# Pre-LN attention and FFN block on one core: in odd rounds, the key, query and probability copies come in front of the last exponentials, and the reciprocals behind them

## The chip, the cores and the metric

The kernel runs on one core of one Trainium2 chip. The metric is the device time of one execution in microseconds, as a median of several runs. The engines are TensorE (PE in the rows, its weight loads apart as PEld), VectorE (DVE), ScalarE (ACT), GpSimd (POOL) and SyncE (SP), which here issues the transfers to and from HBM.

## The reference

`x` is 32 sequences of 256 rows of 128 features; attention has 16 heads of 64, the FFN 512 hidden units. Row `i` may look at keys `j < i + 64`.

```python
    x = x + _L0_attn_ref(_layernorm(x, axis=-1), ...)
    x = x + _L0_ffn_ref(_layernorm(x, axis=-1), ...)

def _L0_attn_ref(x, W1, b1, W2, b2, Wg, bg, Wo, bo):
        h = jax.nn.silu(x @ W1.T + b1) @ W2.T + b2
        qkv = h @ Wg.T + bg
...
        dots = jnp.einsum('bhid,bhjd->bhij', q, k) * HEAD_DIM ** (-0.5)
        mask = j >= i + WINDOW
        dots = jnp.where(mask, -jnp.inf, dots)
        attn = jax.nn.softmax(dots, axis=-1)
        out = jnp.einsum('bhij,bhjd->bhid', attn, v)
        return out @ Wo.T + bo

def _L0_ffn_ref(x, w1, b1, w2, b2):
        h = jax.nn.gelu(jnp.einsum('bse,eh->bsh', x, w1) + b1, approximate=False)
        return jnp.einsum('bsh,he->bse', h, w2) + b2
```

## The kernel before

The 32 sequences are worked off in 16 groups of two (`GROUP` = 512 rows), and each group in 8 rounds `u` = 0 to 7 (the functions named `unit`), one for each pair of heads. Groups 1 to 14 run in a hardware loop on each engine; group 0 and group 15 are written out apart, since they leave work out at the ends. The FFN of all groups follows behind group 15. Matmul operands are split into a high and a low part (`q_hi`, `q_lo`), so each product is three matmuls (`split_product`, lines 214 to 216).

No scheduler orders the work: each engine runs its own list in the order in which `unit` writes it, and the engines are held together by semaphores. What one round of one pair does:

- TensorE: the scores of both sequences (line 650), for which the round's queries and keys must be split (`q_ready`, `k_ready`) and the score banks must be free. These banks hold the transposed probabilities of the pair before, and are free when both copies of them are done (`pt_ready`: ScalarE copies the first head's, VectorE the second head's). In odd rounds then the weighted values of two earlier pairs (line 683, 32 matmuls). Then the key product and the query product of the next pair, the transposes of the previous pair's probabilities (lines 660 and 664; they need GpSimd's scaling, `norm_done`), in even rounds two output projections (`out_projection`; they need `o_ready` of the pair), and last the tasks of the table `TASKS`: a block of value rows (`v`), or a step of the next group (`tx`, `m1`, `m2`) or of the previous one (`ty`). The product `m2` in round 6 needs `s_ready`.
- VectorE: row minima of the negated scores (line 1136), reciprocals of the row sums (line 1145), the low parts of keys and queries (line 1107), the second head's copy of the transposed probabilities (lines 1188 and 1191).
- ScalarE: the exponentials with their row sums (line 907, four for each sequence, two of them for each head), the high parts of keys (line 898) and queries (line 917), the first head's copy of the transposed probabilities (line 937), the attention output with its bias (`o_f`, `values_out`), value rows (line 923).
- GpSimd: the scaling of the probabilities by the reciprocals (`normalise`, lines 408 and 413; the second sequence's scaling begins with line 408), and in odd rounds twice the split of the attention output (`values_parts`, lines 420 and 423), one ahead of the second sequence's scaling and one behind it. In round 6 the split of the next group's activation (`silu_parts`, lines 438 and 440) stands at the head of its list.

The even rounds' `unit` on ScalarE already puts keys, queries and one copy in front of the second sequence's exponentials; the odd rounds' does all four exponentials of the second sequence first. The `inv_ready` count, which the reciprocals raise, is what `normalise` waits for.

Of the kernel before, what the change touches and what calls it, by code (L numbers as in the profile page):

```python
# [83 lines left out]
def preln_block(nc, x, w1t, w2t, wgt, wot, fw1, fw2, biases, out):  # L84
    ctx = ExitStack()
    with ctx:
# [197 lines left out]
        def tasks_before(it, u, first, last):  # L284

            return [None, None] if first and u == 0 else (tasks(it, u - 1, first, last) if u else tasks(
                it - 1, PAIRS - 1, False, False))
# [608 lines left out]
        def _(act):  # L896
# [3 lines left out]
            def exponentials(g, s, heads=(0, 1)):  # L900

                for hd in heads:
                    act.wait_ge(min_done, g * 2 + hd + 1)
                    for i in range(2):
                        n = 2 * hd + i
                        a = probs[:, s % 4, PROBS_OFF[hd][i]:PROBS_OFF[hd][i] + KEYS[i]]
                        last = act.activation(a, a, ACT.Exp, bias=row_min[:, s % 4, n:n + 1], scale=-1.0,  # L907
                                              accum_out=row_sum[:, s % 4, n:n + 1])
                if hd == 1:
                    last.then_inc(exp_done, 1)  # L910
# [24 lines left out]
            def probs_t_out(g, b, p):  # L935
                act.wait_ge(t_done, g * 2 + 1)
                act.copy(probs_t[:, p % 2, 0, slice(*PT_COPIED[b])], s_ps[b][0][:, slice(*T_SPAN[b])]).then_inc(pt_ready[0], 1)  # L937
# [47 lines left out]
            def unit(it, u, first, last):  # L985
                n = it * PAIRS + u
                task = tasks_before(it, u, first, last)[1]
                if task:
                    evacuate(task)
                if u == Y_AT and not first:  # L990
                    projection_out(it - 1)
                if first and u == 0:
                    evacuate(("k", it, 1))
                    evacuate(("q", it, 1))
                exponentials(n * 2, 2 * u)
                if u % 2:
                    if not (first and u == 1):
                        values_out(n - 3, (u - 3) % PAIRS, first, ring[0])
                    exponentials(n * 2 + 1, 2 * u + 1)
                if not (last and u == PAIRS - 1 or first and u == 0):  # L1000
                    evacuate(("k", *pair_after(it, u)))
                    evacuate(("q", *pair_after(it, u)))
                if last and u == PAIRS - 1:
                    f_xnt_out(1, 1)
                if u % 2 == 0:
                    exponentials(n * 2 + 1, 2 * u + 1, (0,))
                if not (first and u == 0):
                    probs_t_out(n * 2 - 2, 0, u - 1)
                if u % 2 == 0:
                    exponentials(n * 2 + 1, 2 * u + 1, (1,))  # L1010
                if not (first and u == 0):
                    probs_t_out(n * 2 - 1, 1, u - 1)
                if u % 2 and not (first and u == 1):
                    values_out(n - 2, (u - 2) % PAIRS, first, pv_ps)
                task = tasks(it, u, first, last)[0]
                if task:
                    evacuate(task)
# [51 lines left out]
            n = GROUPS * SLOTS  # L1069
# [32 lines left out]
        def _(dve):  # L1102
# [40 lines left out]
            def reciprocals(g, s):  # L1143
                dve.wait_ge(exp_done, g + 1)
                dve.reciprocal(inv_sum[:, s % 4, :], row_sum[:, s % 4, :]).then_inc(inv_ready, 1)  # L1145
# [85 lines left out]
            def unit(it, u, first, last):  # L1231
                n = it * PAIRS + u
                odd_task = None if u % 2 else tasks_before(it, u, first, last)[0]
                if odd_task and odd_task[0] != "v":
                    evacuate(odd_task)
                row_maxima(n * 2, 2 * u, first)
                if first and u == 0:
                    dve.wait_ge(wq_scaled, 2)
                    wqk_high(*QK_PIECES[1]).then_inc(wqk_hi_ready, 1)
                even_task = tasks_before(it, u, first, last)[1]  # L1240
                if even_task and even_task[0] != "v":
                    evacuate(even_task)
                row_maxima(n * 2 + 1, 2 * u + 1, first)
                if first and u == 0:
                    evacuate(("k", it, 1))
                    evacuate(("q", it, 1))
                reciprocals(n * 2, 2 * u)
                following = 0 if last else it + 1
                if u == MOMENTS_AT:
                    if first:  # L1250
                        dve.wait_ge(x_1_in, 16)
                    if last:
                        dve.wait_ge(x1_ready, 2)
                    moments(following, it + 1, stats_done, mv_ready)
                if u == NORMAL_AT:
                    normal_x(following, it + 1, rstd_ready, xn_ready)
                    if first:
                        dve.wait_ge(x_rest_in, 16)
                if first and u == PAIRS - 2:
                    dve.wait_ge(x_tail_in, 16)  # L1260
                if u == F_MOMENTS_AT[0] and last:
                    moments(1, 0, f_stats, f_mv)
                if u == F_MOMENTS_AT[1] and last:
                    dve.wait_ge(f_xn, 1)
                    moments(2, 1, f_stats, f_mv)
                if u == F_NORMAL_AT and last:
                    normal_x(1, 0, f_rstd, f_xn)
                if u == SILU_AT and not last:
                    silu(it + 1)
                if u % 2:  # L1270
                    reciprocals(n * 2 + 1, 2 * u + 1)
                if first and u == 0:
                    for i in range(V_FIRST):
                        dve.wait_ge(v_done, i + 1)
                        dve.tensor_copy(v[:, i, 0:512], FIRST_V_PS[i][:, :]).then_inc(v_first, 1)
                    wqk_high(*QK_PIECES[2]).then_inc(wqk_hi_ready, 1)
                elif not (last and u == PAIRS - 1):
                    evacuate(("k", *pair_after(it, u)))
                    evacuate(("q", *pair_after(it, u)))
                if not (first and u == 0):  # L1280
                    for b in range(2):
                        probs_t_out(n * 2 - 2 + b, b, u - 1)
                        if last and u == PAIRS - 1 and b == 0:
                            f_xnt_out(1, 1)
                if u % 2 == 0:
                    reciprocals(n * 2 + 1, 2 * u + 1)

            def group(it, first=False, last=False):
                for u in range(PAIRS):
# [85 lines left out]
            n = GROUPS * SLOTS  # L1375
# [57 lines left out]
```

## Time and profile before

| what | value |
|---|---|
| median of 3 runs | 1188.73 us (1188.67 to 1190.14) |
| the profiled execution's own time | 1190.74 us |
| its span, first to last instruction | 1189.0 us |
| TensorE busy | 1151.9 us, 97% |
| TensorE weight loads busy | 950.5 us, 80% |
| ScalarE busy | 1014.4 us, 85% |
| VectorE busy | 905.1 us, 76% |
| GpSimd busy | 857.2 us, 72% |
| mean granted TensorE clock | 0.994 |

The busy time of TensorE counts pipelined matmuls whose ends are modelled, so a short gap between two matmuls can be wider than the idle time shows. Attention takes the span up to about 1080 us, the FFN the rest.

### The profile page before, as it was taken

The numbers are of one execution on the slowest core, as the hardware profiler recorded it, in microseconds if no ns is written. First come the engines' busy times: TensorE is split into PE (matmuls) and PEld (weight loads), VectorE is DVE, ScalarE is ACT, GpSimd is POOL, SyncE is SP. The second block draws the span as 40 slices with busy tenths as digits, with TensorE's granted clock in tenths as the row PEclk, the third lists the DMA queues.
The fourth block names the chain that finished last, engine by engine and source line by source line (L and its number), as shares of the span: only waits on it lengthen the run. The fifth ranks groups of instructions, "written<-read, shape, count | busy, mean of one in ns | idle before, by whom it ended". The sixth has DMA issues, their size and how long they took to land. (4 is left out here: it accounts for less than half of the span.)

```text
span 1189.0 us, 32942 instructions
## 1 busy us (share of the span) xinstructions
PE 1151.9 (97%) x9553; PEld 950.5 (80%) x9553; DVE 905.1 (76%) x3532; ACT 1014.4 (85%) x3073; POOL 857.2 (72%) x1694
## 2 busy tenths in 40 slices
PE   7999999999999999999999999999999999999998
PEld 6778787878888888878888888888788887877887
DVE  8767777777777777777777777877777777786996
ACT  6778888898888888888888888888888888978997
POOL 6787777868787777778687877788786878774220
PEclk9899999999999999999999999999999999999999
DMA  5100000000000000000000000000000000000112
GB/s 183 54 2 2 1 1 0 0 0 0 0 0 0 0 0 0 0 0 0 0 0 0 0 0 0 0 0 0 0 0 0 0 0 1 1 2 1 45 35 62
DMA packets 13122, 11.58 MB, mean 10 GB/s; under 512 B 672, under 2 KB 10400, under 8 KB 13088
## 3 DMA queue, kind: packets, MB, share of 16 engines
q1 hardware_dynamic: 13088, 11.16, 3.2%
q8 instruction: 17, 0.28, 0.1%
q14 instruction: 17, 0.14, 0.0%
HBM read 6.96 MB, written 4.19 MB: 9 GB/s over the span
## 5 line engine op out<-in xcount | busy, mean ns | idle before, releaser
L907 ACT ACTIVATE work<-work,row_min 128x192 f32<-128x192 f32 (+1 forms) x1024 | 481.9, 476 | 129.6 <-DVE row_min L1136 129.6
L413 POOL TENSOR_SCALAR work<-work,inv_sum 128x256 f32<-128x256 f32 (+2 forms) x1024 | 436.8, 440 | 134.8 <-DVE inv_sum L1145 132.8
L1136 DVE CUSTOM_DVE_ANT_0 work<-bank,mask 128x192 f32<-128x192 f32 (+1 forms) x512 | 169.4, 387 | 92.0 <-PE bank L650 86.0
L683 PE MATMUL bank<-work,v 128*64 128x256 f32 (+1 forms) x2048 | 208.1, 356 | 0.0
L664 PE MATMUL bank<-ident,work 128*128 128x128 f32 x1536 | 204.1, 273 | 0.8 <-DVE row_min L1136 0.8
L907 ACT ACTIVATION_READ_ACCUMULATOR work<-work,row_min 128x1 f32 x1024 | 197.3, 193 | 0.0
L664 PEld LDWEIGHTS bank<-ident,work 128*128 128x128 f32 x1536 | 180.0, 141 | 16.3 <-issue 1.4
L650 PE MATMUL bank<-k_hi,q_hi 64*128 64x192 f32 (+1 forms) x1024 | 166.7, 311 | 22.0 <-DVE work L1188 21.1
L683 PEld LDWEIGHTS bank<-work,v 128*64 128x64 f32 x2048 | 141.5, 137 | 53.4 <-issue 0.7
L423 POOL TENSOR_TENSOR o_lo<-o_f,o_hi 128x512 fp32r<-128x512 f32 x128 | 165.2, 1291 | 10.7
L1136 DVE CUSTOM_DVE_ANT_0 work<-bank,mask_turned 128x192 f32<-128x192 f32 (+1 forms) x512 | 168.7, 386 | 0.0
L650 PE MATMUL bank<-k_lo,q_hi 64*128 64x192 f32 (+1 forms) x1024 | 150.6, 276 | 0.0
L650 PE MATMUL bank<-k_hi,q_lo 64*128 64x192 f32 (+1 forms) x1024 | 150.2, 275 | 0.0
L650 PEld LDWEIGHTS bank<-k_hi,q_hi 64*128 64x128 f32 x1024 | 105.0, 187 | 51.0 <-issue 33.9
L1145 DVE RECIPROCAL inv_sum<-row_sum 128x4 f32<-128x4 f32 x256 | 45.2, 176 | 118.3 <-ACT work L907 112.0
L408 POOL TENSOR_SCALAR work<-work,inv_sum 64x64 f32<-64x64 f32 x256 | 80.0, 312 | 71.9 <-DVE inv_sum L1145 69.1
L1188 DVE COPY work<-bank 128x384 f32<-128x384 f32 x256 | 129.7, 547 | 1.8 <-PE bank L664 1.8
L1107 DVE SCALAR_TENSOR_TENSOR k_lo<-bank,bias,k_hi 128x512 fp32r<-128x512 f32 (+1 forms) x129 | 95.8, 743 | 43.4 <-ACT k_hi L898 43.4
L214 PE MATMUL bank<-both_hi,w_hi 128*128 128x512 f32 (+1 forms) x271 | 117.8, 435 | 0.7 <-issue 0.7
L937 ACT COPY work<-bank 128x384 f32<-128x384 f32 x256 | 113.7, 472 | 0.9 <-PE bank L664 0.9
L650 PEld LDWEIGHTS bank<-k_lo,q_hi 64*128 64x128 f32 x1024 | 105.8, 188 | 0.0
L650 PEld LDWEIGHTS bank<-k_hi,q_lo 64*128 64x128 f32 x1024 | 105.4, 188 | 0.0
(151 smaller groups left out, 2519.8 us busy)
## 6 DMA issues: line engine op xcount, KB each, us to landing
out<-x_all SPq DMA_DIRECT2D x15, 256.0 KB, 2.3
x_all<-in_wgt SPq DMA_DIRECT2D x2, 448.0 KB, 4.3
x_all<-in_wgt SPq DMA_DIRECT2D x2, 256.0 KB, 4.1
late_raw<-in_wot SPq DMA_DIRECT2D x1, 512.0 KB, 6.2
late_raw<-in_fw SPq DMA_DIRECT2D x2, 256.0 KB, 6.8
x_all<-in_x SPq DMA_DIRECT2D x2, 128.0 KB, 2.5
x_all<-in_x SPq DMA_DIRECT2D x1, 256.0 KB, 6.1
out<-x_all SPq DMA_DIRECT2D x2, 128.0 KB, 1.9
```

The costliest lines, as they stand in the source:

```text
L214: eng.matmul(out_ap, w[0], a[0], start=first, stop=False)
L408: pool.tensor_scalar(probs[0:WINDOW, s % 4 - 1, inner], probs[0:WINDOW, s % 4, inner], scale[0:WINDOW], 1.0, ALU.mult, ALU.mult)
L413: last = pool.tensor_scalar(a, a, scale, 1.0, ALU.mult, ALU.mult)
L423: pool.tensor_tensor(o_lo[:, p % 2, :], o_f32[:, :], o_hi[:, p % 2, :].bitcast(F32), ALU.subtract).then_inc(o_ready, 1)
L650: last = pe.matmul(dst, q[head, queries], own, start=n == 0, stop=n == 2)
L664: last = pe.transpose(s_ps[b][hd][:, to:to + P], own[:, at:at + P], ident[:, :])
L683: last = pe.matmul(dst, v[:, 2 * b + j, head:head + HEAD_DIM], src, start=j == 0, stop=j == 1)
L907: last = act.activation(a, a, ACT.Exp, bias=row_min[:, s % 4, n:n + 1], scale=-1.0, accum_out=row_sum[:, s % 4, n:n + 1])
L937: act.copy(probs_t[:, p % 2, 0, slice(*PT_COPIED[b])], s_ps[b][0][:, slice(*T_SPAN[b])]).then_inc(pt_ready[0], 1)
L1107: return dve.scalar_tensor_tensor(out=dst, in0=src, scalar=bias[:, col:col + 1] if isinstance(col, int) else col, in1=hi.bitcast(F32), op0 ...
L1136: last = dve.tensor_tensor_reduce(out=probs[:, s % 4, PROBS_OFF[hd][i]:PROBS_OFF[hd][i] + KEYS[i]], in0=s_ps[s % 2][hd][:, M_OFF[i]:M_OFF[ ...
L1188: last = dve.tensor_copy(probs_t[:, p % 2, 1, slice(*PT_COPIED[b])], s_ps[b][1][:, slice(*T_SPAN[b])])
```

## The change

Two functions change, both in what an odd round does.

On ScalarE an odd round did the second sequence's exponentials of both heads, then the next keys' and queries' high parts, then both copies of transposed probabilities. Now it does the second sequence's exponentials of the first head alone, then keys, queries and both copies, and then the exponentials of the second head. On VectorE the second sequence's reciprocals, which stood ahead of the low parts in odd rounds, now stand behind the copies of the transposed probabilities, where the even rounds have them. Even rounds, TensorE, GpSimd and the transfers are as they were.

```diff
@@ scalar: unit
                 if u % 2:
                     if not (first and u == 1):
                         values_out(n - 3, (u - 3) % PAIRS, first, ring[0])
-                    exponentials(n * 2 + 1, 2 * u + 1)
+                    exponentials(n * 2 + 1, 2 * u + 1, (0,))
                 if not (last and u == PAIRS - 1 or first and u == 0):
                     evacuate(("k", *pair_after(it, u)))
                     evacuate(("q", *pair_after(it, u)))
...
                 if not (first and u == 0):
                     probs_t_out(n * 2 - 1, 1, u - 1)
+                if u % 2:
+                    exponentials(n * 2 + 1, 2 * u + 1, (1,))
                 if u % 2 and not (first and u == 1):
                     values_out(n - 2, (u - 2) % PAIRS, first, pv_ps)
@@ vector: unit
-                if u % 2:
-                    reciprocals(n * 2 + 1, 2 * u + 1)
...
-                if u % 2 == 0:
-                    reciprocals(n * 2 + 1, 2 * u + 1)
+                reciprocals(n * 2 + 1, 2 * u + 1)
```

ScalarE in an odd round of group 0, with the semaphores each instruction waits for; rows with `-` stand there before, rows with `+` now:

```order
 L907 ACTIVATE work,row_sum<-work,row_min 128x192 [waits min_done]
 L907 ACTIVATE work,row_sum<-work,row_min 128x256
-L907 ACTIVATE work,row_sum<-work,row_min 128x192 [waits min_done]
-L907 ACTIVATE work,row_sum<-work,row_min 128x256
-L898 ACTIVATE k_hi<-bank,bias 128x512 [waits k_done]
-L917 ACTIVATE q_hi<-bank,bias_q 128x512 [waits q_done]
-L937 COPY work<-bank 128x384 [waits t_done] x2
+L898 ACTIVATE k_hi<-bank,bias 128x512 [waits k_done]
+L917 ACTIVATE q_hi<-bank,bias_q 128x512 [waits q_done]
+L937 COPY work<-bank 128x384 [waits t_done] x2
+L907 ACTIVATE work,row_sum<-work,row_min 128x192 [waits min_done]
+L907 ACTIVATE work,row_sum<-work,row_min 128x256
 L898 ACTIVATE o_f<-bank,bias 128x512 [waits o_ready,pv_done]
```

The second head's two exponentials went from the front of `k_hi` to the front of `o_f`, past four instructions.

VectorE in round 1 of a group in the loop, before, from the first sequence's reciprocals on; `work` is the tile of the probabilities, and the last row is the next round's first row minimum:

```order
L1145 RECIPROCAL inv_sum<-row_sum 128x4
L1124 TENSOR_SCALAR xn<-x_all,mean_var,rstd 128x128 x4
L1145 RECIPROCAL inv_sum<-row_sum 128x4
L1154 REGISTER_ALU
L1107 SCALAR_TENSOR_TENSOR k_lo<-bank,bias,k_hi 128x512
L1107 SCALAR_TENSOR_TENSOR q_lo<-bank,bias_q,q_hi 128x512
L1187 ISA
L1188 COPY work<-bank 128x384
L1187 ISA
L1188 COPY work<-bank 128x384
L1191 TENSOR_TENSOR work<-bank,own_half 128x2x128
...
L1136 ISA work,row_min<-bank,mask 128x192
```

And now (every line number of this engine is two higher):

```order
L1147 RECIPROCAL inv_sum<-row_sum 128x4
L1126 TENSOR_SCALAR xn<-x_all,mean_var,rstd 128x128 x4
L1156 REGISTER_ALU
L1109 SCALAR_TENSOR_TENSOR k_lo<-bank,bias,k_hi 128x512
L1109 SCALAR_TENSOR_TENSOR q_lo<-bank,bias_q,q_hi 128x512
L1189 ISA
L1190 COPY work<-bank 128x384
L1189 ISA
L1190 COPY work<-bank 128x384
L1193 TENSOR_TENSOR work<-bank,own_half 128x2x128
L1147 RECIPROCAL inv_sum<-row_sum 128x4
...
L1138 ISA work,row_min<-bank,mask 128x192
```

The second reciprocal went behind five instructions that do work, and stands right in front of the next round's row minima.

## Rows read from the trace of the kernel before

**Rows 1.** Waits from 75 to 1065 us: total us, times, longest

```profile
PE bank L650 <- DVE work L1188: 19.4, 61, 0.6
```

**Rows 2.** Timeline of an odd round, ScalarE: start us, us, what

```profile
313.15 0.47 ACT L907 ACTIVATE work<-work,row_min 128x192 f32<-128x192 f32 x1
...
314.08 0.69 ACT L898 ACTIVATE k_hi<-bank,bias 128x512 fp32r<-128x512 f32 x1
...
314.65 0.70 ACT L917 ACTIVATE q_hi<-bank,bias_q 128x512 fp32r<-128x512 f32 x1
```

**Rows 3.** The same round, VectorE

```profile
314.81 0.75 DVE L1107 SCALAR_TENSOR_TENSOR k_lo<-bank,bias,k_hi 128x512 fp32r<-128x512 f32 x1 [0.40 <-ACT k_hi L898]
...
315.48 0.74 DVE L1107 SCALAR_TENSOR_TENSOR q_lo<-bank,bias_q,q_hi 128x512 fp32r<-128x512 f32 x1
...
316.13 1.01 DVE L1188 COPY work<-bank 128x384 f32<-128x384 f32 x2
...
317.06 0.41 DVE L1191 TENSOR_TENSOR work<-bank,own_half 128x256 f32<-128x256 f32 x1
```

**Rows 4.** The same round, TensorE, up to the next round's scores

```profile
313.17 0.39 PE L216 MATMUL bank<-both_hi,w_lo 128*128 128x512 f32 x1
...
313.87 0.39 PE L216 MATMUL bank<-both_hi,w_lo 128*128 128x512 f32 x1
...
315.61 0.19 PEld L214 LDWEIGHTS bank<-w_hi,both_hi 128*128 128x128 f32 x1 [0.18 <-DVE k_lo L1107]
...
316.83 0.36 PE L650 MATMUL bank<-k_hi,q_hi 64*128 64x192 f32 x2 [0.25 <-DVE work L1188]
```

**Rows 5.** Timeline of the first round of group 0, where ScalarE is idle

```profile
17.62 0.40 PE L216 MATMUL bank<-both_hi,w_lo 128*128 128x512 f32 x1
...
18.06 0.69 ACT L898 ACTIVATE k_hi<-bank,bias 128x512 fp32r<-128x512 f32 x1 [2.04 <-PE bank L216]
```

**Rows 6.** Timeline, end of the even round ahead: second sequence's reciprocals and scaling

```profile
307.89 0.18 DVE L1145 RECIPROCAL inv_sum<-row_sum 128x4 f32<-128x4 f32 x1
...
308.29 0.31 POOL L408 TENSOR_SCALAR work<-work,inv_sum 64x64 f32<-64x64 f32 x1 [1.67 <-DVE inv_sum L1145]
```

**Rows 7.** Timeline, GpSimd behind the odd round, and TensorE's second output projection

```profile
316.12 0.31 POOL L408 TENSOR_SCALAR work<-work,inv_sum 64x64 f32<-64x64 f32 x1
...
318.99 1.30 POOL L423 TENSOR_TENSOR o_lo<-o_f,o_hi 128x512 fp32r<-128x512 f32 x1
...
321.90 0.19 PEld L214 LDWEIGHTS bank<-o_hi,w_hi 128*128 128x128 f32 x1
```

**Rows 8.** Timeline from round 5 into round 6: the way to product m2

```profile
332.91 0.31 POOL L408 TENSOR_SCALAR work<-work,inv_sum 64x64 f32<-64x64 f32 x1
...
333.50 0.41 DVE L1191 TENSOR_TENSOR work<-bank,own_half 128x256 f32<-128x256 f32 x1
...
337.74 1.30 POOL L440 TENSOR_TENSOR s_lo<-z,s_hi 128x512 fp32r<-128x512 f32 x1
...
339.86 0.19 PEld L214 LDWEIGHTS bank<-s_hi,w_hi 128*128 128x128 f32 x1
```

**Rows 9.** Timeline of round 7: last query matmul and its high part

```profile
346.93 0.28 PE L216 MATMUL bank<-both_hi,w_lo 128*128 128x256 f32 x1
...
347.55 0.67 ACT L917 ACTIVATE q_hi<-bank,bias_q 128x512 fp32r<-128x512 f32 x1
```

**Rows 10.** Timeline behind group 15: output projection that waits for GpSimd

```profile
1076.09 1.26 POOL L423 TENSOR_TENSOR o_lo<-o_f,o_hi 128x512 fp32r<-128x512 f32 x1
...
1077.40 0.50 PE L214 MATMUL bank<-o_hi,w_hi 128*128 128x512 f32 x1 [1.23 <-POOL o_lo L423]
```

**Rows 11.** Timeline of rounds 3 and 5: GpSimd's four scalings of the first sequence

```profile
312.46 1.73 POOL L413 TENSOR_SCALAR work<-work,inv_sum 128x192 f32<-128x192 f32 x4 [1.98 <-DVE inv_sum L1145]
...
328.73 0.66 DVE L1183 SCALAR_TENSOR_TENSOR z<-e,z 128x512 f32<-128x512 f32 x1
...
329.01 1.98 POOL L413 TENSOR_SCALAR work<-work,inv_sum 128x192 f32<-128x192 f32 x4 [2.32 <-DVE inv_sum L1145]
```

## The prediction

> **What bounds the kernel now.** I read the table of busy time first: TensorE is busy nearly all the time, so only a wait of TensorE is worth anything. The list of waits comes next. In groups 1 to 14 one wait stands out: the scores of line 650 wait for VectorE's copy of the second head's transposed probabilities, 61 times and 19.4 us, or 0.32 us each time [rows 1]. There are four odd rounds in each of 14 groups, 56 in all, and in the timeline this wait stands behind odd rounds only. So the place is the end of an odd round.
>
> The timeline of one odd round (round 3) shows why. TensorE starts the last key matmul at 313.17 and the last query matmul at 313.87 [rows 4], but ScalarE takes `k_hi` at 314.08 only, since the second sequence's exponentials are in front of it; `q_hi` follows at 314.65 [rows 2]. From there everything is a chain without a gap: `k_lo` at 314.81, `q_lo` at 315.48, the copies from 316.13 [rows 3]. The next round's scores start at 316.83, 0.70 us behind the start of the copies [rows 3, 4]. TensorE lost 0.18 us ahead of the value rows, waiting for `k_lo`, and 0.25 us ahead of the scores [rows 4], together 0.43 us.
>
> **What the change removes.** ScalarE reaches `k_hi` two exponentials earlier: the second head's first one stands at 313.15 [rows 2], so `k_hi` could start there, 0.93 us earlier, were the product done. It isn't. How soon ScalarE can follow a product shows where it is idle: the last key matmul started at 17.62 and `k_hi` at 18.06 [rows 5], 0.44 us later. So `k_hi` moves to 313.17 + 0.44 = 313.61, a gain of 0.47, and `q_hi`, which needs the query product, to 313.87 + 0.44 = 314.31, a gain of 0.34. VectorE: `k_lo` starts 0.73 behind `k_hi` [rows 2, 3], so 314.34, and leaves room for `q_lo` 0.67 later [rows 3], at 315.01. `q_lo` also needs `q_hi`, which takes 0.70 [rows 2]; `k_lo` starts 0.04 behind the end of `k_hi` (314.08 + 0.69 = 314.77 against 314.81), so `q_lo` can start at 314.31 + 0.70 + 0.04 = 315.05. That is 0.43 earlier than now. The copies and the scores behind them move by the same 0.43, to 315.70 and 316.40. TensorE on its side has 0.43 us of waiting to give [rows 4], so the two limits meet: **0.43 us for an odd round**. I take it for rounds 1, 3 and 5.
>
> In round 7 the query product is in six pieces of half the width, and its last one starts at 346.93 while `q_hi` stands at 347.55 [rows 9]. With 0.44 it could start at 347.37, 0.18 earlier; since `q_lo` is at present held 0.06 beyond `q_hi` by `k_lo` ahead of it (315.48 against 314.65 + 0.74, and I take the same gap here), it gains 0.18 + 0.09, and I take **0.25 us** for round 7.
>
> **What the change adds.** Nothing is added but delay: the second head's two exponentials and the reciprocals come later, and behind them are GpSimd's scaling of the second sequence and then the second `values_parts`. ScalarE has room: the four moved instructions take the place of the exponentials, and it waits for scores at the start of each round. The reciprocals now come behind the last VectorE instruction of the copies. That one starts at 317.06 and takes 0.41 [rows 3]; 0.43 earlier, and with the next one starting 0.08 ahead of its end as `q_lo` does (314.81 + 0.75 = 315.56 against 315.48, rows 3), the reciprocals start at 316.96. The exponentials are done by then, barely: after both copies they start near 315.9 and take as long as before, 314.08 - 313.15 = 0.93, plus the last sum. That margin is about 0.1 us. GpSimd follows a reciprocal after 0.40 (307.89 and 308.29, rows 6), so its scaling begins at 317.36 in place of 316.12 [rows 7], 1.24 later, because before it only had to wait for its own first `values_parts`.
>
> Who waits for it? Behind the scaling is `o_lo` of the second pair, which ends at 318.99 + 1.30 = 320.29 [rows 7] and will end at 321.53. TensorE's second output projection loads its weights at 321.90 [rows 7], and 0.43 earlier is 321.47. TensorE follows GpSimd after 0.05 (1076.09 + 1.26 = 1077.35, matmul at 1077.40, rows 10), so the load comes at 321.58, 0.11 late. A weight load is started some way ahead of its matmul (I take 0.1 us as its room), so I cost this at nothing, with 0.11 us a round as its upper bound. The transposes of the second sequence wait for the scaling too, but not for the split behind it.
>
> **Round 6 is different**, since `silu_parts` stands in front there. In round 5 the last copy instruction is at 333.50, GpSimd's scaling at 332.91 and `s_lo` at 337.74 for 1.30 us [rows 8], with GpSimd at work all the way between. New scaling: 333.50 + 0.41 - 0.08 - 0.43 + 0.40 = 333.80, 0.89 later. `s_lo` ends at 339.04 + 0.89 = 339.93, and TensorE's `m2` could load at 339.98. It loads at 339.86 now [rows 8], and would want 339.43. That is 0.55 late, less the 0.1 us by which a load stands ahead of its matmul: **a new wait of 0.45 us in round 6**, which takes back what round 5 gains. Its bounds are nothing (if GpSimd catches up) and 0.55.
>
> **The end.** Behind group 15 the output projection waits 1.23 us for `o_lo` [rows 10], so what GpSimd is late there counts in full. Round 7 of group 15 has no keys or queries to bring forward, yet its exponentials and reciprocals are moved all the same. I price it at the delay of the scaling, 1.24, call it 1.3, with nothing as the lower bound. Group 0 is half filled and stalls elsewhere; I give it nothing.
>
> **The sum.** A group of the loop gains 3 x 0.43 + 0.25 - 0.45 = 1.09 us, and 14 of them 15.3 us. Group 15 gains 3 x 0.43 without an `m2`, and loses 1.3 at the end: nothing. So 15.3 us come off. The profiled execution took 1190.7 us with a span of 1189.0, the median of the runs is 1188.7; the durations are those of the profiled one, and 15.3 us off the median give 1173.4 us.
>
> **A rule weighed.** GpSimd's first four scalings take 1.73 us in round 3 and 1.98 us in round 5, where VectorE's `z<-e,z` runs until 328.73 + 0.66 = 329.39, beside the first of them [rows 11]. So something of VectorE's can cost GpSimd 0.25 us, and the moved scaling now lies wholly under the next round's row minima. The Trainium skill, page "SBUF — State Buffer", section "Who interferes with whom", says that a VectorE instruction with two inputs in SBUF holds up a GpSimd instruction that reads SBUF, and one with a single SBUF input does not. The trace agrees for `z<-e,z`; by that rule the row minima, with one input in PSUM, cost nothing and the sum stays at 15.3 us. Were the row that decides, one such delay in each of the 56 scalings would put `o_lo` 0.11 + 0.25 late in rounds 2, 4 and 0 and `m2` 0.70 late, and a group would lose 3 x 0.25 + 0.25 = 1.0 of its 1.09 us. I go by no delay, since the four scalings of even rounds, which lie in part under row minima, begin with the same 0.31 us piece at 308.29 as in the odd round at 316.12 [rows 6, 7].
>
> **Rivals.**
> 1. *Small gain.* The reciprocals come 0.1 to 0.3 us later than worked out, for one of the two reasons above, and output projections wait too. For it speaks the margin of 0.1 us; the gain would be 0 to 1.0 us less a group, the time 1180 to 1186 us. Chance 0.13.
> 2. *Large gain.* GpSimd catches up ahead of `m2`, or the wait there lies beside another. Then 14 x 0.45 = 6.3 us more come off: 1167 us, and down to 1163 if the odd rounds give 0.5 each. Against it: GpSimd has no idle time from 333 to 339 us. Chance 0.12.
> 3. *No change.* TensorE's stall at the scores stays, because `k_hi` or the copies are held by something else, or `m2` gives back all. Against it are the 0.44 us of the first round [rows 5], and the gapless chain [rows 2, 3]. Time within 1186.4 to 1191.1. Chance 0.07.
> 4. *Slower.* The place is `o_ready` of the second pair, which all even rounds' second projection and, through `silu_parts`, `m2` wait for. Each us that the scaling is later than worked out costs four times in a group. The point from which it decides is 1.09 / 4 = 0.27 us, plus the little slack. If the second head's exponentials ended 0.5 us later than I place them, a group would lose 4 x 0.5 - 1.09 = 0.9 us, and the time would be 1188.7 + 13 = 1202 us. For it speaks only that the moved exponentials wait behind copies that wait for transposes. Chance 0.10.
>
> My own case, 1167 to 1180 us, has 0.58. Faster by more than 0.2% (2.4 us, about what a measurement of this kernel can tell) is then 0.58 + 0.13 + 0.12 = 0.83, within it 0.07, slower 0.10. The range leaves out the slower cases and the no-change one: 1164 to 1185 us. Without the slow side, the likeliest case alone is 1167 to 1180.
>
> **What the profile after would show.** Right: the wait of line 650 for VectorE's copy falls from 19.4 us to a few; in odd rounds `k_hi` starts 0.44 us behind the last key matmul, with ScalarE idle ahead of it for the first time; GpSimd idles ahead of the second sequence's scaling, 1.2 us later; a new wait of `m2` for `s_lo`, about 0.45 us, 14 times; no such wait at the output projections of rounds 0, 2 and 4. Wrong: projections that wait for `o_lo`, or a reciprocal that waits for the exponentials. The prediction fails as a whole if the scores still wait as long, for the copies or for keys and queries.

## The result, and the profile after

The changed kernel takes 1173.77 us (median of 4 runs, 1173.42 to 1173.99) against 1188.84 us before (4 runs): a ratio of 0.9871, 95% interval 0.9854 to 0.9888, or 15.1 us faster (13.3 to 17.4 by the interval). The forecast was 1173.4 us. The sum came out almost exactly; that is partly luck, as the terms below show.

First the wait that the prediction started from, in the same stretch of groups 1 to 14 as [rows 1] (total us, times, longest):

```profile
DVE k_lo L1109 <- ACT k_hi L898: 115.2, 103, 2.5
...
ACT k_hi L898 <- PE bank L216: 21.1, 59, 0.5
...
PE bank L650 <- DVE work L1190: 4.5, 17, 0.3
PE bank L214 <- POOL s_lo L440: 4.0, 14, 0.3
```

The scores' wait for VectorE's copy went from 19.4 to 4.5 us. ScalarE now waits for the key product ahead of `k_hi`, 59 times, about once in each odd round. And 14 times, once in a group, the product `m2` waits for `s_lo`, which it never did before.

The odd round that answers to [rows 2 to 4], now from 301.77 us on (start us, us, what):

```profile
307.10 0.39 PE L216 MATMUL bank<-both_hi,w_lo 128*128 128x512 f32 x1
...
307.53 0.69 ACT L898 ACTIVATE k_hi<-bank,bias 128x512 fp32r<-128x512 f32 x1 [0.34 <-PE bank L216]
...
307.79 0.39 PE L216 MATMUL bank<-both_hi,w_lo 128*128 128x512 f32 x1
...
308.22 0.69 ACT L917 ACTIVATE q_hi<-bank,bias_q 128x512 fp32r<-128x512 f32 x1
308.25 0.75 DVE L1109 SCALAR_TENSOR_TENSOR k_lo<-bank,bias,k_hi 128x512 fp32r<-128x512 f32 x1 [2.06 <-ACT k_hi L898]
...
308.94 0.75 DVE L1109 SCALAR_TENSOR_TENSOR q_lo<-bank,bias_q,q_hi 128x512 fp32r<-128x512 f32 x1
...
309.61 1.01 DVE L1190 COPY work<-bank 128x384 f32<-128x384 f32 x2
309.69 0.46 ACT L907 ACTIVATE work<-work,row_min 128x192 f32<-128x192 f32 x1
...
310.30 0.36 PE L650 MATMUL bank<-k_hi,q_hi 64*128 64x192 f32 x2
...
310.87 0.17 DVE L1147 RECIPROCAL inv_sum<-row_sum 128x4 f32<-128x4 f32 x1
...
311.27 0.31 POOL L408 TENSOR_SCALAR work<-work,inv_sum 64x64 f32<-64x64 f32 x1 [1.20 <-DVE inv_sum L1147]
```

`k_hi` starts 0.43 us behind the start of the last key matmul, in place of 0.91. The scores start 0.69 behind the copies, as before, and the round is 8.54 us long. The reciprocals and the scaling come where they were expected: 0.33 us behind the start of the last copy instruction, and 0.40 behind the reciprocals. The margin of the exponentials was as thin as forecast: their last sum is read until 310.73 us, 0.14 us ahead of the reciprocals.

The way to `m2` in round 6 that answers to [rows 8]:

```profile
326.58 0.42 DVE L1193 TENSOR_TENSOR work<-bank,own_half 128x256 f32<-128x256 f32 x1
...
326.91 0.17 DVE L1147 RECIPROCAL inv_sum<-row_sum 128x4 f32<-128x4 f32 x1
...
327.31 0.31 POOL L408 TENSOR_SCALAR work<-work,inv_sum 64x64 f32<-64x64 f32 x1 [0.91 <-DVE inv_sum L1147]
...
332.13 1.30 POOL L440 TENSOR_TENSOR s_lo<-z,s_hi 128x512 fp32r<-128x512 f32 x1
...
333.55 0.19 PEld L214 LDWEIGHTS bank<-s_hi,w_hi 128*128 128x128 f32 x1 [0.46 <-issue]
333.58 0.48 PE L214 MATMUL bank<-s_hi,w_hi 128*128 128x512 f32 x1 [0.28 <-POOL s_lo L440]
```

GpSimd, idle for 0.91 us ahead of the scaling, works without a gap until `s_lo` ends at 333.43, and `m2` loads its weights 0.12 us later. The row gives only 0.28 us of idle time ahead of the matmul; what the wait costs, 0.51 us, is measured by the run e4 below.

For all comparisons below I use one number per round: the distance from its first score matmul to the next round's, as the median over the 14 groups of the loop (nearly all within 0.05 us of each other; the exception is group 1, which follows the written-out group 0: its round 1 took 9.29 us before, and its round 0 takes 7.73 us now), and the length of all 14 groups together, both worked out from the starts in each trace.

| kernel | round 0 | 1 | 2 | 3 | 4 | 5 | 6 | 7 | 14 groups, us |
|---|---|---|---|---|---|---|---|---|---|
| before | 7.73 | 9.02 | 7.24 | 8.98 | 7.50 | 8.93 | 7.50 | 8.93 | 922.0 |
| full change | 7.81 | 8.54 | 7.24 | 8.54 | 7.51 | 8.53 | 8.09 | 8.55 | 907.3 |
| e2, VectorE's part alone | 7.73 | 9.03 | 7.24 | 8.99 | 7.51 | 8.93 | 8.11 | 8.93 | 930.9 |
| e3, round 5 as before | 7.81 | 8.54 | 7.24 | 8.54 | 7.50 | 8.93 | 7.50 | 8.56 | 904.6 |
| e4, short s_lo | 7.81 | 8.54 | 7.24 | 8.54 | 7.51 | 8.53 | 7.58 | 8.56 | 900.3 |
| e5, scaling later | 7.81 | 8.54 | 7.46 | 8.54 | 7.73 | 8.54 | 8.35 | 8.56 | 917.4 |
| e6, activation early | 7.81 | 8.54 | 7.23 | 8.54 | 7.51 | 8.53 | 7.68 | 8.56 | 901.6 |
| e8, all behind | 8.74 | 8.53 | 8.04 | 8.54 | 8.31 | 8.54 | 8.91 | 8.55 | 954.3 |
| e9, between | 7.72 | 8.54 | 7.30 | 8.53 | 7.57 | 8.53 | 7.75 | 8.55 | 903.1 |

The profiled spans went from 1189.0 to 1172.1 us, 16.9 us. The loop's groups give 922.0 - 907.3 = 14.7 us of it, group 0 gives 2.1, group 15 up to the start of its last round 0.6 (57.2 to 56.6 us), and what lies behind that start takes back 0.7 (123.7 to 124.4 us). That is 1.8 us more than the medians differ by. The profiled execution of the kernel before took 1190.74 us, 1.9 us above its median, and about 1.5 us of it is a stretch of group 0 at TensorE's lower clock, told in the last section. So the effect is the 15.1 us of the medians, and most of the excess belongs to that one execution.

### The profile page after: what moved, and what is told of

It reads as the page before. It is cut to its first block and busy times, and to the rows that moved or that the text cites. A ratio compares the mean times of both kernels' runs of the same rounds, so it can differ in the third digit from the quotient of the medians.

```text
span 1172.1 us, 32942 instructions
## 1 busy us (share of the span) xinstructions
PE 1145.9 (98%) x9553; PEld 946.9 (81%) x9553; DVE 900.2 (77%) x3532; ACT 1031.1 (88%) x3073; POOL 857.1 (73%) x1694
## 5 line engine op out<-in xcount | busy, mean ns | idle before, releaser
L937 ACT COPY work<-bank 128x384 f32<-128x384 f32 x256 | 120.3, 470 | 3.1 <-PE bank L664 0.9
L898 ACT ACTIVATE k_hi<-bank,bias 128x512 fp32r<-128x512 f32 (+1 forms) x129 | 87.1, 675 | 23.9 <-PE bank L216 23.9
```

The lines of the kernel that those rows point to most:

```text
L898: return act.activation(dst, src, ACT.Identity, bias=bias[:, col:col + 1])
```

## The experiments

The theory: odd rounds gain because `k_hi` follows the key product at once, which takes both halves of the change; the price is GpSimd's second scaling, which comes later and passes this on through `silu_parts` to `m2`. The rivals: one of the two halves does it all; round 6 loses for another reason; ScalarE's order has more to give.

**Each half alone.** e1 leaves the reciprocals of odd rounds where they were; e2 leaves the exponentials where they were.

```diff
 e1, vector: unit
+                if u % 2:
+                    reciprocals(n * 2 + 1, 2 * u + 1)
...
-                reciprocals(n * 2 + 1, 2 * u + 1)
+                if u % 2 == 0:
+                    reciprocals(n * 2 + 1, 2 * u + 1)
 e2, scalar: unit
-                    exponentials(n * 2 + 1, 2 * u + 1, (0,))
+                    exponentials(n * 2 + 1, 2 * u + 1)
...
-                if u % 2:
-                    exponentials(n * 2 + 1, 2 * u + 1, (1,))
```

> The ScalarE part of the change alone: in odd rounds the reciprocals stay ahead of the low parts of keys and queries on VectorE, while the second head's exponentials are already behind the copies. Theory (the order on the two engines belongs together): the reciprocals wait for exponentials that now end 8.9 us into an odd round, so k_lo starts there at 9.1 in place of 6.5 us, the copies at 10.5 and the next scores at 11.2; an odd round takes 11.2 us against 8.9 to 9.0 before, and some 60 of them make the kernel about 130 us slower than before, near 1320 us. Rival (only the place of k_hi on ScalarE matters): as the full change, 1174 us.

Measured: 1388.5 us, 1.1675 of before (1.1637 to 1.1714). The timeline of VectorE and TensorE at the end of such a round, which began at 365.95:

```profile
374.94 0.18 DVE L1147 RECIPROCAL inv_sum<-row_sum 128x4 f32<-128x4 f32 x1 [4.57 <-ACT work L907]
375.04 0.75 DVE L1109 SCALAR_TENSOR_TENSOR k_lo<-bank,bias,k_hi 128x512 fp32r<-128x512 f32 x1
...
375.84 0.19 PEld L214 LDWEIGHTS bank<-w_hi,both_hi 128*128 128x128 f32 x1 [2.30 <-DVE k_lo L1109]
...
377.06 0.35 PE L650 MATMUL bank<-k_hi,q_hi 64*128 64x192 f32 x2 [0.25 <-DVE work L1190]
```

The reciprocals wait 4.57 us, `k_lo` starts 9.09 us into the round, and the round takes 11.1 us: the mechanism is the one expected. The time is not: 1388 in place of 1320 us. Even rounds grew as well, by 1.1, 1.4 and 1.5 us for rounds 2, 4 and 6 (8.38, 8.90 and 9.00 us), and here TensorE's granted clock fell:

```profile
core 0: 1391.4 us, clock 0.931
```

With waits of 2.3 us in each odd round, the granted clock went to its lower level, 1.2 GHz, about three times in a group, mostly for 3.4 us each time, and in nearly all groups these stretches lie in rounds 2, 4 and 6 or begin just ahead of them. Round 0, where they are absent in 12 of the 14 groups, kept its 7.73 us. The three rounds together cost 4.0 us a group, or 57 of the 68 us by which the estimate missed. That cost had no place in the expectation.

> The VectorE part alone: the reciprocals of odd rounds behind the copies, all four exponentials still ahead of k_hi. Theory (GpSimd's scaling is the price): odd rounds stay at 8.9 to 9.0 us, since k_hi comes no earlier; the scaling starts 1.3 to 1.7 us later, m2 waits about 0.5 us for s_lo and the second output projections 0.1 to 0.2 us each for o_lo; a group loses about 1.0 us, the kernel takes 1203 us (1198 to 1208). Rival (the reciprocals' place costs nothing by itself, the price comes from the exponentials): 1189 us.

Measured: 1201.1 us, 1.0102 of before (1.0086 to 1.0117). Odd rounds are those of before, round 6 has grown by 0.61 us. The second projections' weight loads did wait for `o_lo`, 0.16 us each, as expected:

```profile
PEld bank L214 <- POOL o_lo L423: 6.7, 41, 0.2
```

But no matmul behind them came later (before, such a load started at 321.90 and its matmul at 322.13, 0.23 us apart; in e2 they are 0.11 apart), and rounds 0, 2 and 4 did not grow; so the loop lost 8.9 us in place of 14. The profiled execution is only 8.4 us longer than the profiled one of before (1199.13 against 1190.74 us), but that one had the slow stretch in group 0 of about 1.5 us. The medians' 12 us lie further apart because three of the four executions of e2 took 1200.5 to 1201.7 us, two of them with a mean granted clock of 0.993 in place of 0.997. The price of the late reciprocals is real and sits in round 6. Neither half is worth anything without the other: one costs 12 us, the other 200.

**What round 6 lost, tried in two ways.** e3 keeps the old order in round 5. e4 has the full change, and leaves out three quarters of `s_lo`, which keep old values.

```diff
 e3, scalar and vector: unit
-                    exponentials(n * 2 + 1, 2 * u + 1, (0,))
+                    exponentials(n * 2 + 1, 2 * u + 1, (0, 1) if u == 5 else (0,))
...
-                if u % 2:
+                if u % 2 and u != 5:
                     exponentials(n * 2 + 1, 2 * u + 1, (1,))
...
+                if u == 5:
+                    reciprocals(n * 2 + 1, 2 * u + 1)
...
-                reciprocals(n * 2 + 1, 2 * u + 1)
+                if u != 5:
+                    reciprocals(n * 2 + 1, 2 * u + 1)
 e4, gpsimd: silu_parts
-                pool.tensor_tensor(s_lo[:, :], z1[:, :], s_hi[:, :].bitcast(F32),
+                pool.tensor_tensor(s_lo[:, 0:P], z1[:, 0:P], s_hi[:, 0:P].bitcast(F32),
```

> The change in odd rounds 1, 3 and 7 only; round 5 has the order of before on both engines. Theory (what round 6 lost comes from round 5's later scaling): round 5 goes back from 8.53 to 8.93 us and round 6 from 8.09 to 7.50 us, so a loop group gains 0.19 us over the full change, 2.7 us in all; group 0 loses again 0.75 us in round 5 and up to 1.0 us in round 6 that the full change gave it. Near 1172.5 us (1171 to 1174). Rival (round 6 is longer for a reason of its own, such as the later end of group work everywhere): round 6 stays at 8.09, the kernel is 14 x 0.40 us and more slower than the full change, 1180 us.

Measured: 1173.2 us, 0.9863 (0.9848 to 0.9878). Round 5 is back at 8.93 and round 6 at 7.50 us to the hundredth, and the loop is 2.7 us shorter than with the full change. Round 5's part of the change gains 0.40 us and costs 0.59: it is a loss by itself. The rival is out. The whole kernel is only 0.6 us faster than with the full change, which the runs can't tell from nothing: in the profiled execution the stretch behind the start of the last round took 126.1 us in place of 124.4, with the granted clock at its lower level for 3.4 us near 1060 us.

> The full change, with s_lo of the loop's silu_parts computed for a quarter of its columns (the rest keeps old values), so that it takes about 0.35 in place of 1.30 us on GpSimd and nothing else moves. Theory (m2 in round 6 waits for s_lo): that wait of 0.52 us goes, round 6 falls from 8.09 to about 7.57 us and the kernel is 7 to 8 us faster than with the full change, near 1166 us. Rival (round 6 waits for the row minima, which start later because of the reciprocals ahead of them): round 6 stays near 8.1 us, 1173.8 us.

Measured: 1165.9 us, 0.9805 (0.9791 to 0.9818). In the timeline of round 6, from 323.60 on, `s_lo` is done 0.41 us before `m2` loads its weights, and `m2` doesn't wait:

```profile
329.39 0.46 POOL L440 TENSOR_TENSOR s_lo<-z,s_hi 128x128 fp32r<-128x128 f32 x1
...
330.26 0.19 PEld L214 LDWEIGHTS bank<-s_hi,w_hi 128*128 128x128 f32 x1
330.38 0.40 PE L214 MATMUL bank<-s_hi,w_hi 128*128 128x512 f32 x1
```

Round 6 falls to 7.58 us. Of its 0.59 us, 0.51 was `m2`'s wait. The last 0.08 stays, and round 0 has the same 0.08. In both the second sequence's transposes start 0.02 us later in the round and what is behind them 0.06 to 0.08, since the row minima start later. In round 6 the reason can be read in VectorE's rows: the reciprocals push the residual of `ty`, and this the row minima, without a gap.

```profile
324.16 0.17 DVE L1147 RECIPROCAL inv_sum<-row_sum 128x4 f32<-128x4 f32 x1
324.25 0.66 DVE L1168 TENSOR_TENSOR x_all<-bank,x_all 128x512 f32 x1
...
324.82 0.35 DVE L1138 CUSTOM_DVE_ANT_0 work<-bank,mask 128x192 f32<-128x192 f32 x1
```

The row minima start 1.22 us into the round, against 1.17 before (334.43 in the round from 333.26). In round 0 they start 1.23 in place of 1.15 us in, but there VectorE idles 0.49 us ahead of them, and e2, with the reciprocals at the same place of the round, starts them at 1.14 and keeps 7.73 us. So in round 0 the reciprocals' place is not the cause by itself. Group 1's round 0, entered from the written-out group 0, also kept 7.73 us; the cause stays open.

**How much room GpSimd has.** e5 adds an instruction ahead of the second scaling in odd rounds.

```diff
 e5, gpsimd: unit
+                if u % 2:
+                    pool.wait_ge(inv_ready, n * 2 + 2)
+                    pool.sem_inc(pool_passed, 1)
+                    pool.tensor_scalar(spare[:, :], ident[:, :], 1.0, 1.0, ALU.mult, ALU.mult)
                 normalise(n * 2 + 1, 2 * u + 1)
```

> The full change, with one more GpSimd instruction (a 128x128 copy of about 0.36 us, with its semaphores 0.4 us) ahead of the second sequence's scaling in each odd round, behind its wait for the reciprocals. Theory (GpSimd's chain has about 0.1 us of room in rounds 0, 2 and 4 and none in round 6): these rounds grow by 0.3 us each and round 6 by 0.4, a group by 1.3, the kernel to about 1192 us (1188 to 1195), so that 0.4 us more on GpSimd turns the gain into a loss. Rival (there is room of half a microsecond in rounds 0, 2 and 4): only round 6 grows, 1180 us.

Measured: 1186.3 us, 0.9970 (0.9959 to 0.9981). The timeline of the scaling and of the projection behind it (the line numbers are one higher on these engines):

```profile
313.64 0.30 POOL L465 TENSOR_SCALAR spare<-ident 128x128 f32<-128x128 f32 x1 [1.17 <-DVE inv_sum L1152]
313.91 0.31 POOL L409 TENSOR_SCALAR work<-work,inv_sum 64x64 f32<-64x64 f32 x1
...
316.79 1.29 POOL L424 TENSOR_TENSOR o_lo<-o_f,o_hi 128x512 fp32r<-128x512 f32 x1
...
318.13 0.19 PEld L215 LDWEIGHTS bank<-o_hi,w_hi 128*128 128x128 f32 x1 [0.41 <-POOL o_lo L424]
```

The instruction moved the scaling by 0.27 us, less than intended. Rounds 2 and 4 grew by 0.22 us and round 6 by 0.26; round 0 did not grow, and why was not followed. So the full change runs with about 0.05 us of room in rounds 2 and 4, and a quarter of a microsecond more on GpSimd takes back 10.1 of the 14.7 us in the loop. The kernel stays under the 1188 to 1195 us expected, and where the gain turns to a loss was not reached; my estimate, a straight line through the loop's numbers, is 1.05 x 0.27 / 0.72 = 0.39 us.

**More of the same on ScalarE.** e8 puts all four exponentials behind the copies.

```diff
 e8, scalar: unit
-                    exponentials(n * 2 + 1, 2 * u + 1, (0,))
...
-                    exponentials(n * 2 + 1, 2 * u + 1, (1,))
+                    exponentials(n * 2 + 1, 2 * u + 1, (0, 1))
```

> The full change, with all four exponentials of the second sequence behind the copies in odd rounds, so that nothing but the first sequence's stands ahead of k_hi. Theory (k_hi is bound by the key product, 0.44 us after the start of its last matmul, so there is nothing more to gain, and the exponentials end 0.9 us later): k_hi stays at 5.76 us of an odd round, the scaling starts 0.8 us later, rounds 0, 2, 4 and 6 grow by 0.75 to 0.85 us each, near 1217 us (1208 to 1225). Rival (ScalarE's order still holds k_hi back): k_hi comes up to 0.4 us earlier and odd rounds fall under 8.5 us, 1165 to 1174 us.

Measured: 1226.4 us, 1.0310 (1.0294 to 1.0326). ScalarE now waits much longer for the key product, and `k_hi` stands where it stood (timeline of an odd round from 314.66 on, 5.76 us in):

```profile
319.99 0.39 PE L216 MATMUL bank<-both_hi,w_lo 128*128 128x512 f32 x1
320.42 0.69 ACT L898 ACTIVATE k_hi<-bank,bias 128x512 fp32r<-128x512 f32 x1 [1.32 <-PE bank L216]
```

0.43 us behind the last matmul again, and odd rounds keep their 8.54 us. The product's end is the bound, so moving two exponentials was as good as moving four. Rounds 2, 4 and 6 grew by 0.80 to 0.82 us, as expected, and round 0 by 0.93, which makes 47.0 us in the loop. The kernel still came out above the 1208 to 1225 us expected, because the places outside the loop lost another 6 us in the profiled execution, where it was at the lower clock for 3.4 us near 1115 us. A second wait came in, which the expectation had left out: transposes that wait for row minima, 20.4 us over the run.

```profile
PE bank L660 <- DVE row_min L1137: 20.4, 61, 0.4
```

**Better than both.** e6 has VectorE compute the next group's activation in round 5 right behind `z1`, and GpSimd split it at the head of round 5. e7 adds the old order for round 7 of group 15.

```diff
 e6, vector: unit
                 if even_task and even_task[0] != "v":
                     evacuate(even_task)
+                if u == SILU_AT and not last:
+                    silu(it + 1)
...
-                if u == SILU_AT and not last:
-                    silu(it + 1)
 e6, shared table: PARTS_AT from 6 to 5
 e7, scalar and vector: unit
-                    exponentials(n * 2 + 1, 2 * u + 1, (0,))
+                    exponentials(n * 2 + 1, 2 * u + 1, (0, 1) if last and u == PAIRS - 1 else (0,))
...
-                if u % 2:
+                if u % 2 and not (last and u == PAIRS - 1):
                     exponentials(n * 2 + 1, 2 * u + 1, (1,))
...
+                if last and u == PAIRS - 1:
+                    reciprocals(n * 2 + 1, 2 * u + 1)
...
-                reciprocals(n * 2 + 1, 2 * u + 1)
+                if not (last and u == PAIRS - 1):
+                    reciprocals(n * 2 + 1, 2 * u + 1)
```

> The full change, with the next group's activation brought forward: VectorE does z<-e,z right behind z1 in round 5, ahead of the second sequence's row minima, and GpSimd does silu_parts at the head of round 5 in place of round 6. All of the reference is computed. Theory (round 6 lost 0.52 us to m2's wait for s_lo, and GpSimd has the room for it in round 5, where it idles 2.3 us ahead of the first scaling and 0.9 ahead of the second): round 6 falls to 7.57 us, round 5 stays at 8.53, 1166 us as in the run with the short s_lo. Rival (the room is not there: o_lo of the first pair comes 1.1 us later and ScalarE's output waits for it, or the second sequence's row minima 0.66 us later hold up the exponentials): round 5 grows by 0.3 to 0.7 us, 1171 to 1176 us.

Measured: 1169.7 us, 0.9834 (0.9821 to 0.9848), between the two expectations. Round 5 did not grow and round 6 fell to 7.68 us, not 7.58. GpSimd had room, but 0.2 us too little (its timeline in round 5, from 316.84 on, and TensorE's second projection behind it):

```profile
320.91 0.62 POOL L438 TENSOR_SCALAR s_hi<-z 128x512 fp32r<-128x512 f32 x1 [1.67 <-DVE z L1185]
...
326.55 0.31 POOL L408 TENSOR_SCALAR work<-work,inv_sum 64x64 f32<-64x64 f32 x1
...
329.42 1.29 POOL L423 TENSOR_TENSOR o_lo<-o_f,o_hi 128x512 fp32r<-128x512 f32 x1
...
330.76 0.19 PEld L214 LDWEIGHTS bank<-o_hi,w_hi 128*128 128x128 f32 x1 [0.28 <-POOL o_lo L423]
```

The second scaling starts 9.71 us into the round, as soon as `o_lo` of the first pair is done, and not at 9.50, as in the full change, when its reciprocals let it; so the projection in round 6 waits. The loop gains 5.7 us of the 7.0 that e4 has. By the medians the gain over the full change is 4.1 us; the profiled executions (1168.45 and 1173.93 us) are 5.5 apart, near the loop's 5.7. Three of e6's other executions took 1169.7 to 1170.1 us with a mean granted clock of 0.994 or 0.995 in place of 0.997, so the medians leave out part of it.

> As the run before, and round 7 of group 15, which has no keys or queries to bring forward, in the order of before on both engines. Theory (the output projection behind group 15 waits for GpSimd): the stretch behind that round's start falls from 124.4 to 123.7 us, 0.7 us less than the run before, 1165.3 us. Rival: no difference.

Measured: 1167.7 us, 0.9817 (0.9803 to 0.9830). The stretch behind the start of the last round is 123.7 us, as before the change, in place of 124.4; the loop is the same as in e6. The medians differ by 2.0 us and the intervals overlap, so what is shown is the 0.7 us in the trace. This is the fastest kernel that computes all of the reference: 1167.7 us.

**Between.** e9 takes the full change and puts the second head's exponentials between ScalarE's two copies, and the reciprocals in front of VectorE's last copy instruction; e10 does so on top of e7.

```diff
 e9, scalar: unit
                 if not (first and u == 0):
                     probs_t_out(n * 2 - 2, 0, u - 1)
-                if u % 2 == 0:
-                    exponentials(n * 2 + 1, 2 * u + 1, (1,))
+                exponentials(n * 2 + 1, 2 * u + 1, (1,))
...
-                if u % 2:
-                    exponentials(n * 2 + 1, 2 * u + 1, (1,))
 e9, vector: probs_t_out, second sequence
                 last = dve.tensor_copy(probs_t[:, p % 2, 1, slice(*PT_COPIED[b])], s_ps[b][1][:, slice(*T_SPAN[b])])
+                if b and between:
+                    between()
 e9, vector: unit
-                        probs_t_out(n * 2 - 2 + b, b, u - 1)
+                        probs_t_out(n * 2 - 2 + b, b, u - 1,
+                                    (lambda: reciprocals(n * 2 + 1, 2 * u + 1)) if u % 2 else None)
...
-                reciprocals(n * 2 + 1, 2 * u + 1)
+                if u % 2 == 0:
+                    reciprocals(n * 2 + 1, 2 * u + 1)
```

> The full change, but in odd rounds the second head's exponentials stand between ScalarE's two copies (as even rounds have them) and the reciprocals stand between VectorE's second copy and its multiplication of the shared block (line 1193 of the changed kernel). Theory (the time of the reciprocals sets GpSimd's chain, and m2's wait with it): the scaling starts 0.3 us earlier, round 6 falls from 8.09 to about 7.8 us; the multiplication comes 0.1 us later and may hold the second sequence's scores by as much, in four rounds of a group. Between 1169 us (nothing held) and 1174 us (both cancel); I take 1171. Rival (the reciprocals there wait for the exponentials and hold everything behind them): even rounds grow by more than 0.2 us, over 1177 us.

Measured: 1169.8 us, 0.9838 (0.9824 to 0.9851). Both effects are in the table: round 6 fell by 0.34 us and round 0 by 0.09, while rounds 2 and 4 grew by 0.06, since the second sequence's scores wait for the later copy (they start 0.86 in place of 0.80 us into round 4). The first is the larger one.

> All three edits together: the activation brought forward, the last round in the old order, and the exponentials and reciprocals in between. Theory: with the activation gone from round 6 there is little left for an earlier scaling to give, 0.1 us in round 6, so 1164 to 1168 us, at best 2 us under the version without the last edit. Rival (the multiplication's 0.1 us counts in four rounds): 1169 to 1172 us.

Measured: 1168.5 us, 0.9826 (0.9813 to 0.9839), between the two ranges given: the loop takes 902.6 us against 901.6 for e7. With the activation gone from round 6 nothing needs the earlier scaling, and the 0.06 us in the even rounds remain. It isn't better than e7.

## Why the prediction came out right

- **The place and the mechanism** were right. The last stall of odd rounds was the chain from `k_hi`, and the 0.44 us read from the first round [rows 5] was the number that set the new time: measured 0.43 in the full change and in e8.
- **0.43 us in rounds 1, 3 and 5**: measured 0.48, 0.44 and 0.40. Round 1 had a longer round before; round 3, the one worked out, is right.
- **0.25 us in round 7**: measured 0.38, the first mis-sized term. I let `q_hi` wait 0.44 us behind the last query matmul, though that matmul is half as wide. It came 0.32 us behind it, as soon as `k_hi` let it:

```profile
340.21 0.69 ACT L898 ACTIVATE k_hi<-bank,bias 128x512 fp32r<-128x512 f32 x1 [0.38 <-PE bank L216]
...
340.60 0.28 PE L216 MATMUL bank<-both_hi,w_lo 128*128 128x256 f32 x1
...
340.92 0.69 ACT L917 ACTIVATE q_hi<-bank,bias_q 128x512 fp32r<-128x512 f32 x1
```

  The working has a slip of its own as well: by its figures `q_lo` was held 0.09 us, not 0.06, and 0.18 + 0.09 is 0.27, of which 0.25 was taken.
- **0.45 us of new wait in round 6**: measured 0.51 (e4 against the full change). On top came 0.08 us each in rounds 6 and 0, which the prediction didn't have. In round 6 it took the reciprocals' new place ahead of the row minima to be free, and it is not; what delays round 0 is open. These misses, 0.06 + 0.16 = 0.22 us, and the three gains above of 0.05, 0.01 and 0.13, less 0.03, nearly cancel: 1.09 us a group were forecast and 922.0 - 907.3 = 14.7, or 1.05, came. That the errors cancel is luck.
- **No wait at the second projections** of rounds 0, 2 and 4: right. In the round above the load started at 315.47, 0.09 us later than the load before it allows (315.15 + 0.23), and its matmul was not held: the bound of 0.11 us was nearly exact. The room, taken as 0.1 us, is a little wider, as e5 showed 0.05 us left, and as e2's loads waited 0.16 us at no cost.
- **The end, 1.3 us**: measured 0.7. The reciprocals came later, but GpSimd had been busy with the first pair until 1073.2 before, so only the part beyond that counted. The output projection's wait went from 1.23 [rows 10] to 2.13 us:

```profile
1060.62 0.50 PE L214 MATMUL bank<-o_hi,w_hi 128*128 128x512 f32 x1 [2.13 <-POOL o_lo L423]
```

- **Group 15** gained 1.05 us in rounds 1, 3 and 5 and lost 0.41 in round 4 (8.26 to 8.67 us), where the prediction had no loss. I didn't try why.
- **Group 0** was given nothing, and the two profiled executions differ by 2.1 us there. In round 5 TensorE waited 1.45 us ahead of the next scores before, and 0.70 us now; 0.36 us came in round 7. Round 6 went from 9.09 to 8.09 us, and this 1.0 us is two things: a slow stretch of TensorE's clock in the execution before, about 1.5 us, less `m2`'s new wait. e3, whose rounds 5 and 6 are those of before, took 7.56 us there. So at an equal clock group 0 gave about 0.6 us.
- **The rule weighed** came out as the trace of before said: the moved scalings, now beside the row minima, take 0.31 and 0.82 us (311.27 and 311.56 in the round above), as at 316.12 before.
- **The slower rival** had the right place. In the full change its condition, a scaling 0.27 us later than worked out, did not come about; e5 made it come about and showed less damage than four times the delay (0.72 us a group for 0.27 us), because round 0 took none of it.

## What to carry to other kernels

Look for what stands in front of the instruction that a chain starts with, and move away only as much as its own input's arrival leaves free: here half the exponentials bought all there was, and the other half would have cost 50 us. Then follow each moved instruction to the engine behind it: its lateness counts only where that engine has no idle time up to the next thing TensorE needs, and that can be one round in eight. A profile by round, not by kernel, shows which rounds should take the change and which should not.

## What the runs showed of the hardware

TensorE's granted clock changed results in several places. Before the change, in round 6 of group 0, the windows show it near the lower level, 1.2 GHz, for 3.6 us (busy time of each engine, granted clock, DMA share, GB/s), behind a wait of 1.45 us:

```profile
69.70:73.30 3.60, 3.60 (x13) 2.91 (x12) 2.96 (x17) 3.29 (x11) 3.43 (x5) 0.53 0.00 0
```

After, in the same stretch of time, with a wait of 0.70 us ahead of that round:

```profile
69.70:73.30 3.60, 3.60 (x24) 3.07 (x23) 2.95 (x12) 3.60 (x13) 3.43 (x6) 1.00 0.00 0
```

The rows hold 13 matmuls against 24 in the same 3.6 us, though the stretch begins 1.7 us into round 6 before and 2.5 us into it after. That round took 9.09 us before and 8.09 after. The slow stretch is no fixed part of the kernel, and the wait of 1.45 us ahead of it does not bring it about by itself: e2 and e3 had the same wait and the same long round 5 there (9.29 and 9.28 us), kept the full clock, and took 8.13 and 7.56 us for round 6.

Such stretches also moved single executions elsewhere. Each of e3, e5 and e8 has one of 3.4 us behind the loop, near 1060, 1074 and 1115 us; in e3 it goes with 1.8 us of extra time. All of the profiled executions have the lower clock for 3.4 to 10.2 us between 28 and 42 us, in rounds 1 and 2 of group 0. A difference of 1 to 2 us between two whole executions therefore says little about an edit; the same round in both traces says more.

And in e1, waits of over 2 us in each odd round went with three stretches of the lower clock in most groups and a mean clock of 0.931, and made its even rounds 4.0 us a group longer.
